# Late residual additions moved to ScalarE and GpSimd, scatters and bias additions re-dealt in a fused decoder layer

### What does this kernel compute?

```python
x = _layernorm(x + attn(_layernorm(x) * ln_gamma + ln_beta, w_qkv, w_out) + b_out)   # rotary, 16 heads
x = _layernorm(x + xattn(x, ctx, ctx))            # softmax(x ctx^T - tri) ctx, scale sqrt(128)
logits = (x @ gate_w + gate_b) / 0.9
keep = one_hot(top_k(logits, 2)); gate = softmax(where(keep, logits, -inf))
h = gelu(x @ w1[e] + b1[e]); y_e = h @ w2[e] + b2[e]
ffn = layernorm(sum_e gate_e * y_e) * ln_g + ln_b
out = _layernorm(x + ffn)
```

### What was edited?

For sets 5 to 7, ScalarE multiplies the centred rows by the reciprocal deviation (`scale`), GpSimd adds the residual, and VectorE takes only the moments of the sum; VectorE's and ScalarE's orders over the three sets are written out anew. TensorE gets 24 filler products between the last tile and the mixing of these sets. Sets 2 and 3 are loaded and mixed two tiles sooner (pairs of set 1 as before). The scatters of the first eight batches go three to a turn in turns 11 to 14 (before: four and two by turns), and those of batches 8 and 9 go before and at slot 0 of turn 15 (before: at slots 0 and 1). `b_out` is added for batches 10 to 15 in turns 2 to 7, in a buffer of its own, in place of turns 8 to 13.

```diff
--- before.py
+++ after.py
@@ -243,13 +243,13 @@
                 self.s_dev = sem(name + "_deviation_made") if tiles > 1 else None
                 self.tiles_done = 0
 
-            def moments(self, dve, tiles, at=0, made=None):
+            def moments(self, dve, tiles, at=0, made=None, by=None):
 
                 k = len(tiles)
                 self.tiles_done += k
                 for t, tile in enumerate(tiles):
                     if made is not None:
-                        dve.wait_ge(s_mixed_pe, made + t + 1)
+                        dve.wait_ge(s_mixed_pe if by is None else by, made + t + 1)
                     dve.bn_stats(self.stats[:, at + t, :], tile).then_inc(self.s_stats, 1)
                 dve.wait_ge(self.s_stats, self.tiles_done)
                 dve.memset(hold[:, :], 0.0)
@@ -335,6 +335,7 @@
         s_rot = sem("rot_made")
         s_probs = sem("probs_normalised")
         s_biased = sem("x_biased")
+        s_ahead = sem("late_x_biased")
         s_xn_lo = sem("xn_lo_made")
 
         s_logits = sem("logits_made")
@@ -374,6 +375,7 @@
         s_shifted = sem("residual_shifted")
         s_z = sem("ffn_scaled")
         s_y3 = sem("ffn_residual_added")
+        s_scaled = sem("late_ffn_scaled_by_root")
         s_res = sem("final_normalised")
         s_out = sem("out_stored")
 
@@ -382,6 +384,10 @@
 
         def bcast(v):
             return v.rearrange("(a n) -> a n", a=1).to_broadcast([128, v.shape[0]])
+
+        def x_biased(n):
+
+            return x_all[:, n, 0:D] if n < BIAS_AHEAD else y_pair[:, n, 1, :]
 
         def group_of(u):
 
@@ -692,12 +698,28 @@
                         gate_first(k)
             gate_first(FIRST_SETS - 1)
             act.activation(table[:, :], euler[:, :], ACT.Sqrt)
-            for k in range(FIRST_SETS, len(SETS)):
-                norm_f.deviation(act, k + 1, WIDE, k % Z_RING * WIDE)
-            for k in range(FIRST_SETS, len(SETS)):
-                norm_3.deviation(act, k + 1, WIDE, k % Z_RING * WIDE)
-                if FIRST_SETS < k:
-                    last_norm(k - 1)
+            def scale(k):
+
+                at = k % Z_RING * WIDE
+                act.wait_ge(norm_f.s_rstd, k + 1)
+                for i in range(WIDE):
+                    ins = act.activation(z1[:, k % Z_RING, i, :], z1[:, k % Z_RING, i, :], ACT.Copy,
+                                         scale=norm_f.rstd[:, at + i:at + i + 1])
+                ins.then_inc(s_scaled, 1)
+
+            first, second, third = range(FIRST_SETS, len(SETS))
+            at_first, at_second, at_third = (k % Z_RING * WIDE for k in (first, second, third))
+            norm_f.deviation(act, first + 1, WIDE, at_first)
+            norm_f.deviation(act, second + 1, WIDE, at_second)
+            scale(first)
+            norm_f.deviation(act, third + 1, WIDE, at_third)
+            scale(second)
+            norm_3.deviation(act, first + 1, WIDE, at_first)
+            scale(third)
+            norm_3.deviation(act, second + 1, WIDE, at_second)
+            last_norm(first)
+            norm_3.deviation(act, third + 1, WIDE, at_third)
+            last_norm(second)
 
 
         @block.gpsimd
@@ -772,6 +794,8 @@
                 b = t.b
                 if t.has(-1):
                     normalise(b - 1, 3)
+                for c, n, j in SCATTER_FIRST.get(b, []):
+                    scatter(c, n, j)
                 if t.has(-3):
                     norm_2.root(pool, b - 2)
                 if t.has(1):
@@ -812,8 +836,13 @@
 
                     if b == -2:
                         pool.wait_ge(s_bout, 16)
-                    pool.wait_ge(s_xc, b + 3)
-                    pool.tensor_tensor(x_all[:, b + 2, 0:D], x_all[:, b + 2, 0:D], bout_bc[:, :], ALU.add).then_inc(s_biased, 1)
+                    if b + 2 < BIAS_AHEAD:
+                        pool.wait_ge(s_xc, b + 3)
+                        pool.tensor_tensor(x_all[:, b + 2, 0:D], x_all[:, b + 2, 0:D], bout_bc[:, :],
+                                           ALU.add).then_inc(s_biased, 1)
+                if BIAS_AHEAD <= b + 8 < B:
+                    pool.wait_ge(s_x[1], 16)
+                    pool.tensor_tensor(x_biased(b + 8), x_all[:, b + 8, 0:D], bout_bc[:, :], ALU.add).then_inc(s_ahead, 1)
                 drain(b, 3)
 
             turns(iteration)
@@ -844,6 +873,12 @@
             k = FIRST_SETS - 1
             norm_f.root(pool, k + 1, WIDE, k % Z_RING * WIDE)
             norm_3.root(pool, k + 1, WIDE, k % Z_RING * WIDE)
+            pool.wait_ge(s_shifted, len(ROUTED))
+            for k in range(FIRST_SETS, len(SETS)):
+                n0, n1 = SETS[k]
+                pool.wait_ge(s_scaled, k - FIRST_SETS + 1)
+                pool.tensor_tensor(z2[:, k % Z_RING, :, :], z1[:, k % Z_RING, :, :], x_all[:, n0:n1, 0:D],
+                                   ALU.add).then_inc(s_y3, WIDE)
 
         @block.vector
         def _(dve):
@@ -1112,8 +1147,11 @@
                     rope_products(b + 1, 3)
                 if t.has(-1):
                     dve.wait_ge(s_attn, b)
-                    dve.wait_ge(s_biased, b)
-                    dve.tensor_tensor(y1[:, :], small_ps, x_all[:, b - 1, 0:D], ALU.add).then_inc(s_y1, 1)
+                    if b - 1 < BIAS_AHEAD:
+                        dve.wait_ge(s_biased, b)
+                    else:
+                        dve.wait_ge(s_ahead, b - BIAS_AHEAD)
+                    dve.tensor_tensor(y1[:, :], small_ps, x_biased(b - 1), ALU.add).then_inc(s_y1, 1)
                     dve.wait_ge(s_y1, b)
                     norm_1.moments(dve, [y1[:, :]])
                 drain(b, 2)
@@ -1230,14 +1268,24 @@
             centre(FIRST_SETS - 1)
             add_residual(FIRST_SETS - 1)
             last_norm(FIRST_SETS - 1)
-            for k in range(FIRST_SETS, len(SETS)):
-                centre(k)
-            for k in range(FIRST_SETS, len(SETS)):
-                invert(norm_f, k)
-                add_residual(k)
-                if FIRST_SETS < k:
-                    invert(norm_3, k - 1)
-                    shift_of(k - 1)
+            def late_moments(k):
+                norm_3.moments(dve, [z2[:, k % Z_RING, i, :] for i in range(WIDE)], k % Z_RING * WIDE,
+                               FIRST_SETS + SETS[k][0] - GROUPS[1][0], s_y3)
+
+            first, second, third = range(FIRST_SETS, len(SETS))
+            centre(first)
+            centre(second)
+            invert(norm_f, first)
+            centre(third)
+            invert(norm_f, second)
+            late_moments(first)
+            invert(norm_f, third)
+            late_moments(second)
+            invert(norm_3, first)
+            shift_of(first)
+            late_moments(third)
+            invert(norm_3, second)
+            shift_of(second)
             k = len(SETS) - 1
             invert(norm_3, k)
             last_norm(k)
@@ -1519,6 +1567,7 @@
                 tile(u)
                 if u == LATE + 1:
                     ranks(4)
+            keep_busy(24)
             pe.wait_ge(s_rsteps, 3 * 4 + 1)
             pe.wait_ge(s_diag[0], B - GROUPS[1][0])
             pe.wait_ge(s_diag[1], B - GROUPS[1][0])
@@ -1542,23 +1591,26 @@
 EARLY_TILES = 12
 LATE = 12
 ACT_HEADS = 8
+
+BIAS_AHEAD = 10
 CHOSEN = [n1 + 3 for n0, n1 in ROUTED[0:4]]
 RANKED = [first + 1 for first in CHOSEN]
 
+SCATTER_FIRST = {15: [(2, 8, 0), (2, 8, 1)]}
 SCATTER_AT = {(10, 0): [(0, 0, 0)], (10, 1): [(0, 0, 1)], (10, 2): [(0, 1, 0)], (10, 3): [(0, 1, 1)],
-              (11, 0): [(0, 2, 0)], (11, 1): [(0, 2, 1)], (11, 2): [(0, 3, 0)], (11, 3): [(0, 3, 1)],
-              (12, 0): [(0, 4, 0)], (12, 1): [(0, 4, 1)],
-              (13, 0): [(1, 5, 0)], (13, 1): [(1, 5, 1)], (13, 2): [(1, 6, 0)], (13, 3): [(1, 6, 1)],
-              (14, 0): [(1, 7, 0)], (14, 1): [(1, 7, 1)],
-              (15, 0): [(2, 8, 0), (2, 8, 1)], (15, 1): [(2, 9, 0), (2, 9, 1)],
+              (11, 1): [(0, 2, 0)], (11, 2): [(0, 2, 1)], (11, 3): [(0, 3, 0)],
+              (12, 1): [(0, 3, 1)], (12, 2): [(0, 4, 0)], (12, 3): [(0, 4, 1)],
+              (13, 1): [(1, 5, 0)], (13, 2): [(1, 5, 1)], (13, 3): [(1, 6, 0)],
+              (14, 1): [(1, 6, 1)], (14, 2): [(1, 7, 0)], (14, 3): [(1, 7, 1)],
+              (15, 0): [(2, 9, 0), (2, 9, 1)],
               (17, 3): [(3, 10, 0), (3, 10, 1)], (18, 0): [(3, 11, 0), (3, 11, 1)], (18, 1): [(3, 12, 0), (3, 12, 1)]}
 COUNTED = [False, False, True, False, True]
 SHIFT_AT = 22
 
 CHOICE = [sum(1 + SUMS[q][2] + (not COUNTED[q]) for q in range(c)) for c in range(len(ROUTED))]
-PAIRS_AT = [30, 32, 35, 38, 41]
-
-MIX_AT = {0: 32, 1: 35, 2: 38, 3: 41}
+PAIRS_AT = [30, 32, 34, 36, 41]
+
+MIX_AT = {0: 32, 1: 35, 2: 37, 3: 39}
 DIAGONALS_FROM = 27
 
 _INS = ['x', 'ctx_1024', 'L0_attn_w_qkv', 'L0_attn_w_out', 'L0_attn_b_out',
```

### What does the profiler show before the change?

The page is one execution under the profiler, slowest core; times in us unless marked ns, Lnnn a source line. Parts: engine busy times, 40 slices in busy tenths (PEclk is TensorE's granted clock), DMA queues, the critical chain, the costliest instruction groups (busy, mean ns, idle before and its releaser), DMA issues.

```text
span 418.7 us, 10762 instructions
## 1 busy us (share of the span) xinstructions
PE 378.4 (90%) x3116; PEld 344.0 (82%) x3116; DVE 307.8 (74%) x1016; ACT 319.5 (76%) x1104; POOL 289.8 (69%) x318
## 2 busy tenths in 40 slices
PE   7789999999999999899999999976889999999740
PEld 6668988998989889798797988965788999998740
DVE  7876789889898888898889879776244352448866
ACT  5588878888788798888978888774788677887702
POOL 6786668666666676568989779856166778887720
PEclk9999999999999999999999999999999999999956
DMA  7999700000000000000000000024355875888331
GB/s 241 260 414 390 203 2 15 2 13 15 2 13 14 2 14 2 14 15 15 26 23 27 16 18 28 15 90 137 96 143 164 218 200 162 231 254 247 111 113 38
DMA packets 34152, 41.93 MB, mean 100 GB/s; under 512 B 4560, under 2 KB 22992, under 8 KB 34096
## 3 DMA queue, kind: packets, MB, share of 16 engines
q1 hardware_dynamic: 29952, 34.61, 27.7%
q0 software_dynamic: 2496, 5.25, 3.5%
q10 hardware_dynamic: 1648, 1.39, 1.1%
HBM read 25.89 MB, written 15.34 MB: 98 GB/s over the span
## 4 chain that ended last, share of the span: by engine, by line
PE 56%; DVE 13%; POOL 9%; ACT 8%; issue 7%; DMA 5%; SPq 0%; ACTq 0%; DVEq 0%; POOLq 0%
PE ps L1315 8%; PE ps L1379 7%; PE ps L1391 6%; PE ps L1323 5%; PE ps L1335 5%; PE ps L1484 4%; PE ps L1289 4%; ACT probs L561 3%; PE ps L1268 3%; PE ps L1270 3%; PE ps L1269 3%; POOL x_slots L728 2%; DVE rope_sin L861 2%; DMA y_pair<-y_tokens 2%; POOL probs L742 1%
## 5 line engine op out<-in xcount | busy, mean ns | idle before, releaser
L561 ACT ACTIVATE probs<-ps,negmax 128x128 f32<-128x128 f32 x256 | 90.5, 369 | 15.1 <-DVE negmax L866 14.2
L738 POOL TENSOR_TENSOR rot<-rope_cos,rope_sin 128x512 f32<-128x512 f32 x64 | 82.2, 1286 | 19.3 <-DVE rope_sin L861 18.9
L523 ACT ACTIVATE g_sb<-ps,vec_cols 128x128 f32<-128x128 f32 x184 | 57.0, 364 | 18.4 <-PE ps L1379 16.8
L1315 PE MATMUL ps<-kT,qT 128*128 128x128 f32 x512 | 68.6, 277 | 0.0
L742 POOL TENSOR_TENSOR probs<-probs,rden 128x512 f32<-128x512 f32 x64 | 66.6, 1040 | 2.9 <-DVE rden L871 2.7
L1315 PEld LDWEIGHTS ps<-kT,qT 128*128 128x128 f32 x512 | 63.7, 192 | 1.6
L757 POOL DMA_INDIRECT y_tokens<-y_out,y_to x46 | 45.7, 994 | 24.8 <-DVE y_out L1014 17.5
L1379 PE MATMUL ps<-xT,w_in 128*128 128x128 f32 x368 | 57.5, 280 | 2.3 <-ACT g_sb L523 2.3
L568 ACT ACTIVATE probsT<-ps 128x512 f32<-128x512 f32 x64 | 38.6, 604 | 26.9 <-PE ps L1323 26.9
L1391 PE MATMUL ps<-w_sb,g_sb 128*128 x368 | 56.4, 277 | 0.8 <-ACT g_sb L523 0.8
L561 ACT ACTIVATION_READ_ACCUMULATOR probs<-ps,negmax 128x1 f32 x256 | 53.0, 207 | 0.0
(11 more groups left out here) (147 smaller groups left out, 842.7 us busy)
## 6 DMA issues: line engine op xcount, KB each, us to landing
w_in<-in_L_ffn_w_dram SPq DMA_DIRECT2D x46, 256.0 KB, 3.6
x_slots<-zeros SPq DMA_DIRECT2D x8, 680.0 KB, 10.2
x_slots<-zeros SPq DMA_DIRECT2D x8, 408.0 KB, 14.8
x_in<-x_slots SPq DMA_DIRECT2D x46, 68.0 KB, 2.4
w_sb<-in_L_attn_w_qkv_dram SPq DMA_DIRECT2D x6, 256.0 KB, 4.8
y_pair<-y_tokens ACTq DMA_DIRECT2D x5, 256.0 KB, 3.9
ctx_in<-in_ctx_dram SPq DMA_DIRECT2D x16, 64.0 KB, 1.9
ctxT_in<-in_ctx_t_dram SPq DMA_DIRECT2D x16, 64.0 KB, 2.0
```

The source lines that it names most:

```text
L523: ins = act.activation(g_sb[:, u % 2, f, :], h_ps[which][:, j * SLOTS:(j + 1) * SLOTS], ACT.Gelu, bias=vec_cols[:, bass.ds(e * FT + (2 + f ...
L561: e = act.activation(probs[:, t, h, :], score_ps[t % 2][:, h * N:(h + 1) * N], ACT.Exp, bias=negmax[:, t, h:h + 1], accum_out=den[:, t, h: ...
L738: pool.tensor_tensor(o, co, si[:, :, ::-1, :], ALU.add).then_inc(s_rot, 1)
L1315: ins = pe.matmul(score_ps[t % 2][:, j * N:(j + 1) * N], qT[:, r, side, pair, :], kT[:, r, pair, :], start=True, stop=True)
```

### How long did it take before?

| | |
|---|---|
| time, median of 3 runs | 419.92 us (418.82 to 421.57) |
| profiled execution | 420.58 us, span 418.7 us |
| TensorE busy | 378.4 us (90%) |
| VectorE busy | 307.8 us (74%) |
| ScalarE busy | 319.5 us (76%) |
| GpSimd busy | 289.8 us (69%) |
| mean granted TensorE clock | 0.974 |
| chain that ended last | PE 56%, DVE 13%, POOL 9%, ACT 8%, issue 7%, DMA 5% |

### What was expected?

TensorE was taken to bound the pipelined turns and expert tiles, waiting in three places. Terms 1.5 - 0.4 + 3.0 + 1.2 + 0.9 + 0.9 = 7.1 us, less about 0.6 us taken back by other waits, gave 413.4 us, range 410 to 417.5.

### What happened to the run time?

Change in run time: -0.66%.

| | before | after |
|---|---|---|
| median | 419.92 us (418.82 to 421.80, 9 runs) | 417.61 us (415.96 to 418.94, 9 runs) |
| profiled execution | 420.58 us, span 418.7 us | 417.07 us, span 415.3 us |

The ratio of the times is 0.9934, with a 95% interval of 0.9911 to 0.9957: faster by 0.7%, 2.3 us by the medians, where 6.5 us were forecast.

What follows compares the result with a forecast made beforehand.

Steps and rivals of the forecast that it cites:

- the end of the kernel: After the tiles: set 3 done earlier 1.2 us, clock kept up 0.9 us, residual additions off VectorE 0.9 us; 3.0 us together.
- the rest of that half: Turns 2 to 14: even scatters without bias beside them save 1.5 us, moved bias additions cost 0.4 us; 1.1 us together.
- Scatter turns: Turns 10 to 14: three scatters in each, and no bias addition beside them, should save about 1.5 us.
- The bias in turns 2 to 7: Six additions put into turns 2 to 7, on a less loaded GpSimd, may cost 0.4 us.
- First tiles: Head of turn 15: last scatter goes some 3.6 us sooner, so nearly all of TensorE's 3.0 us wait should go.
- Sets 2 and 3 sooner: Last tiles: set 3 finished earlier on VectorE lets the last tile's result leave about 1.2 us sooner.
- Fillers: Before the last mixing: filler products keep TensorE's clock up, so the first set is ready about 0.9 us sooner.
- Residual over ScalarE and GpSimd: End: three residual additions of 0.61 us leave VectorE, but each set's way is longer; counted as 0.9 us gained.

### Why was the prediction wrong?

The main cause of the outcome: the change made the launch 0.7% faster (417.61 us against 419.92), not 1.6%, because its two halves each paid back what they had won. The re-dealt scatters and the early bias alone measure 0.9932 of the time before, the whole change 0.9934: the end of the kernel, forecast to bring 3.0 us, brought nothing that can be measured. The largest cost there is GpSimd's closing drain, which the residual additions moved past the last store. And of the first half, moving just the four scatters of batches 8 and 9 measures 0.9924, so the rest of that half, forecast to bring 1.1 us, brought nothing either. How the two halves paid is read from traces, one for each kernel; the timed differences between the changed kernels all lie inside the intervals. Stretches are measured between VectorE's residual of a batch, its result of a tile, and the end.

**Scatter turns, forecast 1.5 us.** Three scatters to a turn in place of four and two, and no bias addition beside them. Up to the residual of batch 13 this came out exactly: 188.3 us from batch 2 in all five traces with it, 189.8 in all three without. The step that failed is that it was summed only to there, without asking what VectorE does beside the GpSimd operations that the scatters push back. The new plan puts scatters into slots 2 and 3 of turn 14. They push GpSimd's rotary addition and softmax product back by one and two scatters, and so beside VectorE's list steps for the third part of the routing. Those take 1.81 and 1.41 us in place of 0.49 and 0.21, one other takes 0.17 in place of 0.72, and turn 15 opens 1.96 us late, within 0.02 us in all five traces. The 1.5 us are given back, with 0.5 us on top. With only the four scatters of batches 8 and 9 moved, turn 15 opens as before. (That kernel also keeps the bias additions in their old turns; no run separates the two. That the scatters do it is read from GpSimd's rows.)

**The bias in turns 2 to 7, forecast to cost 0.4 us.** It cost nothing: from batch 2 to batch 9 it takes 119.2 us after and 119.4 before.

**First tiles, forecast 3.0 us.** The mechanism was right: TensorE's wait for the first rows went from 3.0 to 0.5 us. The size was taken from one profile. The same code took 32.08 us from the residual of batch 13 to the first tile result in one execution and 29.98 us in another (there TensorE waited 1.8 us for the rows, not 3.0); with the scatters re-dealt it takes 29.5 to 30.4 us in five traces. With the four scatters moved and turn 14 left as it was, it takes 27.45 us. So the term is worth 2.5 to 4.6 us alone, and beside the other dealing, whose 2.0 us of delay fall into the same stretch, between 0.4 us lost and 2.6 us gained.

**Sets 2 and 3 sooner, forecast 1.2 us.** The last tile's result does come sooner after the last product, 0.55 us in place of 2.1 from start to start. But VectorE's work did not shrink, it moved: the four steps of sets 2 and 3 now fall between tiles 38 and 43, results come late there, and TensorE, which must have an output buffer back, waits. One of these waits:

```profile
391.29 0.71 PE L1439 MATMUL ps<-w_sb,g_sb 128*128 x4 [0.43 <-DVE y_out L1049]
```

From the result of tile 38 to the last product it takes 12.7 to 12.8 us in the two traces with the sets sooner and 10.7 us in five of the other six (11.1 in one): 2.0 us lost for the 1.5 us won behind the last product. The term is -0.5 us in the traces, and nothing in time (0.9933 with the sets at their old tiles, 0.9934 with them sooner). The step that failed is to count VectorE's lag behind the last product as a gain without asking what TensorE does with a VectorE that is busier earlier.

**Fillers, forecast 0.9 us.** They raise the clock for the last mixing (0.46 us for a pair of records in place of 0.77), and shorten the stretch from the last tile result to the end by 1.5 us (20.2 against 21.7). In time they did not show: scatters and bias with them measure 0.9946, without 0.9932.

**Residual over ScalarE and GpSimd, forecast 0.9 us.** It costs 0.8 us in the traces (20.95 us from the last tile result to the end, against 20.15 with the residual on VectorE), though the path of the data did what was forecast: the last store is complete 18.8 us after the last tile result, against 19.7 us, 0.9 us sooner. The launch ends when every engine has ended, and GpSimd ends with a drain that is over 6.46 us after its last instruction. Before, that was at 408.82 us and hidden; now GpSimd's last addition ends at 408.58 and the drain at 415.04, 1.9 us after the last store is complete. Without a late drain the end follows the last store by 0.4 us, now by 2.1: the drain takes 1.7 us for the 0.9 us won. A single memset of 0.10 us put late on GpSimd in the kernel before made it 2.7 us longer (423.23 us against 420.56), which shows this cost by itself. The forecast followed the chain of data to the last store and stopped there.

VectorE was also held twice by the very additions that were to relieve it: a 128x2 step of 0.17 us takes 0.62 us when the addition of 0.72 us runs beside it. In the timeline after the change, VectorE and GpSimd:

```profile
406.15 0.72 POOL L880 TENSOR_TENSOR z<-z,x_all 128x256 f32<-128x256 f32 x1 [0.71 <-ACT z L706]
406.27 0.62 DVE L259 TENSOR_SCALAR norm_veps<-norm_mv 128x2 f32<-128x2 f32 x1
...
407.71 0.17 DVE L259 TENSOR_SCALAR norm_veps<-norm_mv 128x2 f32<-128x2 f32 x1
407.86 0.72 POOL L880 TENSOR_TENSOR z<-z,x_all 128x256 f32<-128x256 f32 x1 [0.99 <-ACT z L706]
...
407.98 0.62 DVE L1264 SCALAR_TENSOR_TENSOR shift<-norm_mv,norm_rstd 128x2 f32<-128x2 f32 x1
...
409.69 0.16 DVE L1264 SCALAR_TENSOR_TENSOR shift<-norm_mv,norm_rstd 128x2 f32<-128x2 f32 x1
```

The Trainium skill, "SBUF — State Buffer", section "Who interferes with whom", says that VectorE and GpSimd share one pair of ports under an exclusive lock, and that whichever issues first keeps it for a whole instruction while the other blocks fully; this holds for VectorE instructions with two inputs in SBUF or in a 2-port mode. Three of the held steps here have two inputs in SBUF; the fourth (at 406.27 us) has one, and its mode is not recorded. The traces agree in part. In all four cases the held step ends within 0.1 us of the GpSimd operation's end. The two 128x2 steps also start after the addition does; the two list steps at turn 15 start 0.47 and 0.28 us before the wide operation, while a scatter is still running. A 1x80 step of the same kind that ran beside a scatter alone took its usual 0.22 us (at 271.04 us), so the wide operations are what the list steps end with, but why the hold begins ahead of their records is not shown.

**What stays open.** In three of the four traces with fillers (the whole change, the one with the residual back, and the one with scatters, bias and fillers), ScalarE stops for 1.7 to 2.7 us near tile 31, TensorE runs out of work for 1.5 to 1.8 us, and its granted clock is 0.5 for 3.4 us from 367 to 369 us on. From the result of tile 31 to that of tile 35 it takes 11.9 to 12.4 us there, and 10.7 to 11.3 us in the other five. What ScalarE stopped for was a transfer. In two of the three it waited 2.1 and 2.4 us for the last scatter of the first group's tile results, which was complete 5.1 and 5.5 us after its issue, against 2.9 to 3.4 us in the other six traces. In the whole change it waited for the load of set 0 itself, 6.1 us from issue to landing against 4.1 to 5.1 us elsewhere:

```profile
367.40 0.69 ACT L672 ACTIVATE z<-y_pair,pair_g 128x128 f32<-128x128 f32 x2 [1.73 <-DMA y_pair<-y_tokens]
```

Why these landed late is open. The fillers come 25 us later, so no path in the program joins the two, and the fourth trace with fillers lacks the stop; whether it is chance, or how the code lies in memory, was not tried. If it comes in some executions only, it would explain in part why the fillers gain 1.5 us in the traces and nothing in time, and the ten timed runs of scatters, bias and fillers are of two kinds: five with a mean granted clock of 0.974 took 418.2 to 420.1 us, five with 0.978 to 0.989 took 415.6 to 417.4 us. Where in them the clock fell is not recorded. Also not tried is the combination that the readings point to: the four scatters of batches 8 and 9 moved, turns 10 to 14 dealt as before, and the end left on VectorE with the fillers.

### What carries over to other kernels?

Look up when each engine may end, not only when the last data lands: here GpSimd's closing drain is over 6.5 us after its last instruction, and each microsecond by which that falls behind the last store is one on the launch. Before GpSimd gets more work, or its work is shifted in time, look at which small VectorE operations it will then run beside, since one of 0.2 us can take 1.4. And take a wait that is to be removed from more than one execution: the same 3.0 us wait was 1.8 us in the next.

### What did the runs show of the hardware?

- GpSimd closed the program with a drain that was over 6.44 to 6.46 us after its last instruction in all eight traces, also in the one where a wait of 12.6 us and a memset of 0.10 us came before it. The drains of ScalarE and VectorE were over 0.03 to 0.05 us after their last instruction.
- VectorE's held operations were elementwise ones that read SBUF (a product of 128x32, a product on one partition of 1x64, a scalar operation of 128x2, a cast of 128x4). Beside the first of the late GpSimd additions (404.71 us), a reciprocal of 128x2 took its usual 0.15 us, and the centring of two tiles that reads PSUM its usual 0.60 us.
- TensorE's granted clock fell to 0.5 (1.2 GHz) for 3.4 us after ScalarE's stops of 1.7 to 2.7 us in the tiles, during which TensorE idled 1.5 to 1.8 us; after an idle time of 1.3 us among the tiles in another trace (only batches 8 and 9 moved) it stayed at 1.0. During the fillers, 5.5 us of products that nobody reads, it stayed at 1.0.
